# Layer 0 of a factorization tower: four of seven chunks as float32r high and low parts, written by GpSimd

## The diff under test

Chunks 1, 2, 4 and 5 of layer 0 are split, in every group but group 0. GpSimd copies the finished product to a float32r tile (high) and subtracts that from the product (low); TensorE then does three float32r matmuls (w0 high x high, w0 low x high, w0 high x low) where it did one float32 matmul. The split tiles are three slots, used in turn by four chunks, so the split into a slot waits for the matmuls that read it last. The high and low parts of w0 are written once, ahead of the loop. GpSimd's order within a group changes: it was products 0 to 2 and then the gathers with products between; it is products 0 to 3 with their splits, five gathers, products 4 to 6 with their splits, five gathers. The tiles h1 and h2 of the dense network become views of the first terms buffer.

```diff
+SPLIT_CHUNKS = (1, 2, 4, 5)
+SLOTS = 3
...
+        w0_high = sb("w0_high", [CHUNK_ROWS, len(SPLIT_CHUNKS), S], F32R)
+        w0_low = sb("w0_low", [CHUNK_ROWS, len(SPLIT_CHUNKS), S], F32R)
...
+        pair_high = [sb(f"pair_high{n}", [CHUNK_ROWS, GROUP], F32R) for n in range(SLOTS)]
+        pair_low = [sb(f"pair_low{n}", [CHUNK_ROWS, GROUP], F32R) for n in range(SLOTS)]
...
-        h1 = sb("h1", [P, TOP1 // P, ROWS])
-        h2 = sb("h2", [P, TOP2 // P, ROWS])
+        flat = terms[0][:, :, :].rearrange("p s t -> p (s t)")
+        h1 = flat[:, 0:TOP1 // P * ROWS].rearrange("p (m r) -> p m r", r=ROWS)
+        h2 = flat[:, TOP1 // P * ROWS:(TOP1 + TOP2) // P * ROWS].rearrange("p (m r) -> p m r", r=ROWS)
...
+            def split(n, g, c):
+                q, at = n * GROUPS + g, SPLIT_CHUNKS.index(c)
+                slot, k = at % SLOTS, rows_of(c)
+                if at >= SLOTS:
+                    pool.wait_ge(s_chunk, q * CHUNKS + (SPLIT_CHUNKS[at - SLOTS] + 1))
+                else:
+                    last = max(x for x in range(len(SPLIT_CHUNKS)) if x % SLOTS == slot)
+                    pool.wait_ge(s_chunk, (q - 1) * CHUNKS + (SPLIT_CHUNKS[last] + 1))
+                p = pairs[g % 2][0:k, c, :]
+                pool.wait_ge(s_prod, q * CHUNKS + (c + 1))
+                pool.sem_inc(s_carry_pool, 1)
+                nc.gpsimd.tensor_copy(pair_high[slot][0:k, :], p).then_inc(s_phigh, 1)
+                pool.wait_ge(s_phigh, (q - 1) * len(SPLIT_CHUNKS) + (at + 1))
+                nc.gpsimd.tensor_tensor(pair_low[slot][0:k, :], p, pair_high[slot][0:k, :], ALU.subtract)\
+                    .then_inc(s_plow, 1)
...
-                    for c in range(3):
+                    for c in range(CHUNKS):
...
                         products(nc.gpsimd, *group_of(n, g), c)
-                    for j in range(GATHERS):
-                        if j >= 2 and j % 2 == 0 and 2 + j // 2 < CHUNKS:
-                            products(nc.gpsimd, *group_of(n, g), 2 + j // 2)
-                        if mine:
-                            k = (g - 1) * GATHERS + j
-                            gather(g + 2, j, ids_block[:, k:k + 1])
+                        if c in SPLIT_CHUNKS:
+                            split(*group_of(n, g), c)
+                        if c == 3:
+                            gathers(range(5))
+                    gathers(range(5, GATHERS))
...
-                pe.wait_ge(s_prod, q * CHUNKS + (c + 1))
-                mm = nc.tensor.matmul(x1_ps[:, :], w0_pair[0:k, c, :], pairs[g % 2][0:k, c, :],
-                                      start=first, stop=last)
+                if c not in SPLIT_CHUNKS or isinstance(n, int) and n * GROUPS + g == 0:
+                    pe.wait_ge(s_prod, q * CHUNKS + (c + 1))
+                    mm = nc.tensor.matmul(x1_ps[:, :], w0_pair[0:k, c, :], pairs[g % 2][0:k, c, :],
+                                          start=first, stop=last)
+                else:
+                    at = SPLIT_CHUNKS.index(c)
+                    high, low = (x[at % SLOTS][0:k, :] for x in (pair_high, pair_low))
+                    pe.wait_ge(s_plow, (q - 1) * len(SPLIT_CHUNKS) + (at + 1))
+                    nc.tensor.matmul(x1_ps[:, :], w0_high[0:k, at, :], high, start=first, stop=False)
+                    nc.tensor.matmul(x1_ps[:, :], w0_low[0:k, at, :], high, start=False, stop=False)
+                    mm = nc.tensor.matmul(x1_ps[:, :], w0_high[0:k, at, :], low, start=False, stop=last)
...
+            act.wait_ge(s_w0, 2)
+            for h in range(2):
+                nc.scalar.copy(w0_high[:, 2 * h:2 * h + 2, :],
+                               w0_pair[:, SPLIT_CHUNKS[2 * h]:SPLIT_CHUNKS[2 * h] + 2, :]).then_inc(s_w0h, 1)
...
+            for h in range(2):
+                dve.wait_ge(s_w0h, h + 1)
+                nc.vector.tensor_tensor(w0_low[:, 2 * h:2 * h + 2, :],
+                                        w0_pair[:, SPLIT_CHUNKS[2 * h]:SPLIT_CHUNKS[2 * h] + 2, :],
+                                        w0_high[:, 2 * h:2 * h + 2, :], ALU.subtract).then_inc(s_w0l, 1)
```

More of the change, by code:

```diff
@@ L182, in dlrm_tower @@
         s_prod = sem("products_ready")
+        s_w0h = sem("w0_high_ready")
+        s_w0l = sem("w0_low_ready")
+        s_carry_pool = sem("carries_a_wait_of_pool")
+        s_phigh = sem("pair_high_ready")
+        s_plow = sem("pair_low_ready")
         s_chunk = sem("layer0_chunks_done")
@@ L353, in body, with gathers @@
                     mine = more or g == 1
-                    for c in range(3):
+                    def gathers(js):
+                        for j in js:
+                            if mine:
+                                k = (g - 1) * GATHERS + j
+                                gather(g + 2, j, ids_block[:, k:k + 1])
+                    for c in range(CHUNKS):
                         if g == 1 and c == 2:
@@ L503, in _ @@
             pe.wait_ge(s_w1l, SPLITS)
+            pe.wait_ge(s_w0l, 2)
             def tile_work(n, t, ahead):
```

## The computation

```python
e = jnp.stack([tbl_0[ids[:, 0]], ..., tbl_38[ids[:, 38]]], axis=1)      # 512 x 39 x 16
x0 = xk = e
for idx, s in enumerate([128, 128, 128]):
    w = weights[idx].reshape(39, fk, s)                                  # fk: 39, 128, 128
    out = jnp.einsum('bid,bjd,ijs->bsd', x0, xk, w) + biases[idx][None, :, None]
    outs.append(out)
    xk = out
z = jnp.sum(jnp.concatenate(outs[1:], axis=1), axis=-1)                  # 512 x 256
h = jnp.maximum(jnp.concatenate([z, dense_ctx], axis=1) @ W_top1 + b_top1, 0.0)
h = jnp.maximum(h @ W_top2 + b_top2, 0.0)
y = h @ W_top3
```

## Baseline

| | us |
|---|---|
| median of 3 runs | 700.32 |
| profiled execution, its own time | 701.3 |
| its span | 699.5 |
| TensorE matmuls busy (2746) | 658.2 |
| VectorE busy | 552.5 |
| ScalarE busy | 493.9 |
| GpSimd busy | 293.3 |
| share of the chain that ended last | PE 62%, DVE 24%, issue 8% |
| granted TensorE clock, mean | 0.99 |

### One profiled run, no edit

How to read it: one execution, slowest core, us unless ns; L and a number is a source line. 1 busy time by engine, 2 the same in 40 slices (tenths; PEclk the granted TensorE clock), 3 DMA queues, 4 the chain that set the end, 5 groups by cost and what they waited for, 6 DMA issues and landing times.

```text
span 699.5 us, 11519 instructions
## 1 busy us (share of the span) xinstructions
PE 658.2 (94%) x2746; PEld 475.6 (68%) x2746; DVE 552.5 (79%) x1335; ACT 493.9 (71%) x1597; POOL 293.3 (42%) x274
## 2 busy tenths in 40 slices
PE   0689999999999999999999999999999999999998
PEld 0257676776777677677777677676777777777547
DVE  2368989898966989898965989898975989899800
ACT  2147878787855878787855978787865878689621
POOL 6778887637280553627180462728140400000000
PEclk9999999999999999999999999999999999999879
DMA  6576504040400304040310404040310400000000
GB/s 208 130 223 202 165 4 125 5 122 6 119 8 8 118 4 123 4 122 6 93 33 3 123 4 122 5 122 5 82 40 0 123 0 1 1 1 0 1 0 1
DMA packets 56958, 43.06 MB, mean 62 GB/s; under 512 B 37205, under 2 KB 40138, under 8 KB 56773
## 3 DMA queue, kind: packets, MB, share of 16 engines
q1 hardware_dynamic: 51781, 41.21, 19.7%
q0 software_dynamic: 5120, 1.29, 2.3%
HBM read 40.54 MB, written 1.94 MB: 61 GB/s over the span
## 4 chain that ended last, share of the span: by engine, by line
PE 62%; DVE 24%; issue 8%; DMA 2%; POOL 1%; SPq 1%; DVEq 1%; ACT 0%
PE x_ps L394 13%; PE bank L422 12%; PE bank L424 12%; PE bank L423 12%; DVE x L706 11%; DVE chain L727 10%; PE g_ps L445 5%; PE g_ps L435 4%; POOL emb L340 1%; DVE terms L727 1%; PE bank L465 1%; PE bank L464 1%; PE bank L469 1%; PE turn_ps L379 1%; DVE chain L725 1%
## 5 line engine op out<-in xcount | busy, mean ns | idle before, releaser
L574 ACT ACTIVATE terms<-bank,x_tokens 128x128 f32<-128x128 f32 x1472 | 451.8, 509 | 126.2 <-PE bank L424 117.1
L422 PE MATMUL bank<-w_high,x_high 128*128 128x512 f32 (+1 forms) x640 | 297.6, 465 | 13.8 <-DVE chain L727 10.3
L424 PE MATMUL bank<-w_high,x_low 128*128 128x512 f32 (+1 forms) x640 | 248.7, 389 | 0.0
L423 PE MATMUL bank<-w_low,x_high 128*128 128x512 f32 (+1 forms) x640 | 248.4, 388 | 0.0
L727 DVE SCALAR_TENSOR_TENSOR chain<-bank,x_tokens,chain 128x128 f32<-128x128 f32 x768 | 218.6, 346 | 32.5 <-PE bank L424 32.1
L706 DVE TENSOR_REDUCE x<-terms 128x32 f32<-128x800 f32 x256 | 239.7, 980 | 0.0
L223 POOL TENSOR_TENSOR pairs<-pairs,firsts 117x512 f32<-117x512 f32 x90 | 115.7, 1298 | 223.2 <-DMA pairs<-x_scratch 221.9
L422 PEld LDWEIGHTS bank<-w_high,x_high 128*128 128x128 f32 x640 | 120.1, 188 | 74.7 <-DVE chain L727 30.9
L423 PEld LDWEIGHTS bank<-w_low,x_high 128*128 128x128 f32 x640 | 120.5, 188 | 38.4 <-issue 17.3
L340 POOL DMA_INDIRECT emb<-in_tables,ids_block x130 | 125.0, 962 | 30.0 <-issue 28.9
L424 PEld LDWEIGHTS bank<-w_high,x_low 128*128 128x128 f32 x640 | 120.0, 188 | 25.8
(11 more groups left out here) (45 smaller groups left out, 187.5 us busy)
## 6 DMA issues: line engine op xcount, KB each, us to landing
pairs<-x_scratch SPq DMA_DIRECT2D x96, 234.0 KB
firsts<-x_scratch SPq DMA_DIRECT2D x16, 234.0 KB
w<-in_w SPq DMA_DIRECT2D x4, 624.0 KB, 9.4
fields_twice<-x_scratch SPq DMA_DIRECT2D x32, 78.0 KB
pairs<-x_scratch SPq DMA_DIRECT2D x32, 78.0 KB
w<-in_w SPq DMA_DIRECT2D x1, 2496.0 KB, 11.0
emb<-in_tables,ids_block POOLq DMA_INDIRECT x130
x_scratch<-emb SPq DMA_DIRECT2D x16, 72.0 KB, 2.3
```

Source lines behind the costliest of these rows:

```text
L422: nc.tensor.matmul(ps, high, w1_high[:, ws], start=True, stop=False)
L423: nc.tensor.matmul(ps, high, w1_low[:, ws], start=False, stop=False)
L424: nc.tensor.matmul(ps, low, w1_high[:, ws], start=False, stop=True).then_inc(s_y, 1)
L574: ins = nc.scalar.activation(terms[t % 2][:, :, ACT_FIELDS.index(i)], bank[k % RING][:, S * r:S * (r + 1)], ACT.Copy, scale=x0_tokens[t // ...
```

## Forecast, written ahead of the run

TensorE was taken to bound the second and third tile of every group, VectorE the other two. 700.3 less 8.4 us (14 groups) plus 8.0 (group 1) is 699.9; predicted 699.5 us, range 693 to 707.

## Measured

New time over old: 0.9947, so faster.

The changed kernel takes 695.88 us (median of 20 runs, 691.32 to 699.91) against 699.81 us for the kernel before on the same chips (20 runs). The ratio is 0.9947, 95% interval 0.9921 to 0.9972: 3.7 us less, between 2.0 and 5.5.

The account below looks back on a forecast made before the run.

Parts of the forecast that it names:

- A split chunk holds TensorE 0.71 us instead of 0.85: Layer 0, second and third tile of groups 2 to 15: four shorter chunks give back 0.6 us a group, 8.4 us.
- VectorE's smaller wait: VectorE's wait for the first bank, 0.54 us against 1.55 in the other TensorE-bound tile; 0.6 us within or about it.
- Later groups don't wait for GpSimd: Groups after group 1: GpSimd's work for a group takes 32.5 us against a period of 37.4 us, so no wait.
- TensorE stands still about 8 us in group 1: Group 1, once: TensorE wants the sixth chunk at 62.10 us, GpSimd has it at 70.2; about 8 us lost.
- The nearly complete cancelling: Whole kernel: 8.4 us gained in groups 2 to 15 against 8.0 us lost at the start; 699.5 us predicted.
- the forecast's path: Group 1: GpSimd's six products (7.8), four splits (10.4) and five gathers (6.5 us) ahead of the sixth chunk's end.
- Copies of w0 and h1, h2 without effect: Before the first load, w0's copies fall in idle ScalarE and VectorE time; h1 and h2 in the terms buffer add no wait.

## Review

### Why the prediction was right in the outcome and wrong in one term

The kernel got 0.5% faster, clear of noise, where the forecast had nearly nothing (699.5 after 700.3 us). The main cause of the measured 0.5% is that two terms oppose each other, and the second is smaller than foreseen: TensorE's chunks are shorter, 8.35 us over 14 groups, and once, in group 1, GpSimd has the splits ready too late, 5.27 us. 8.35 less 5.27 is 3.1 us of the 3.7 measured (interval 2.0 to 5.5). Both terms were shown by runs: with float32 matmuls again and the splits kept the kernel took 1.0049 times the time of before, and with GpSimd's gathers moved behind its products, which takes nearly all of the lateness away (0.44 us are left in the trace), 0.9853 times, where the change as made gives 0.9947.

- *A split chunk holds TensorE 0.71 us instead of 0.85, and four of them give 0.6 us a group, because they all stand in tiles that TensorE bounds.* Right: 0.60 us a group. The forecast held the 0.6 us of a whole group against VectorE's smaller wait, 0.54 us; each of the two tiles needs only its own 0.3. The wait ahead of tile 3 fell from 0.54 to 0.29 us, so the slack would have done for more.
- *Later groups don't wait for GpSimd.* Right: in the whole run TensorE waited for a split twice, 3.8 us in all, both in group 1, and GpSimd's work for a group, where it ran without waiting, took 29.8 us (from the first product of group 2 at 74.08 to that of group 3 at 103.88) in a period of 36.75 us; 32.5 us were foreseen.
- *TensorE stands still about 8 us in group 1, because GpSimd has the sixth chunk ready at 70.2 us and TensorE wants it at 62.1.* This term was mis-sized: it measured 5.27 us. The four splits had been taken at 2.6 us each, two operations at the price of a multiplication. The conversion to float32r took 0.61 us and not 1.3, so a split took 2.1 us from product to product (59.91 to 63.28 less 1.29) and four splits 2.1 us less; the five gathers took 6.0 and not 6.5 us, and GpSimd began 1.1 us earlier in the profiled run (44.01 against 45.14), for which no cause was shown. The split of the sixth chunk was ready at 66.7 us.
- *What the forecast left out:* TensorE stood idle for 3.85 us, 0.79 at the third chunk and 3.06 at the fifth, and not at the sixth. Behind the wait of 3.06 us the granted clock was 0.50 from 63.3 to about 66.5 us, and the matmuls of that stretch took about 1.7 us longer. But this took the place of a wait: TensorE came to the sixth chunk at 67.06 us, 0.4 us after its split was ready, where by estimate it would have come at 65.6 at full clock and waited. So the forecast's path, GpSimd's work up to the sixth chunk's split, did set the loss, and the half clock added about 0.4 us. With float32 matmuls again and the splits kept, two executions at a mean clock of 1.000 (3.3 us at half clock in a span of 698 us would make it 0.998) still took 4.7 us more on average than two of before at 1.000.
- *The nearly complete cancelling, 699.5 us.* The time was 695.9. The loss in group 1 was 2.7 us smaller than foreseen; of the 4.0 us between the sum of 699.9 and the measured time, 0.5 is that the kernel before took 699.8 and not 700.3 us over more runs, and 0.8 lies within the interval of the measured difference.
- *Copies of w0 and h1, h2 without effect.* Right as far as the runs can tell: with these and the new order alone the kernel took 0.9993 times the time of before (interval 0.9958 to 1.0028), and in the trace its 14 groups took 549.36 us against 549.62.

The Trainium skill, page "GPSIMD Engine Reference", section "3.1 Elementwise — side-by-side cycle accounting", puts an operation of two inputs at about 2.6 cycles an element, and the best case of a tight loop at about 1.8, 768 ns for 512 elements. By that an operation of two inputs, as a multiplication is, costs more than the best case, and the trace agrees, with 1293 and 1299 ns. The copy, of one input, took 611 ns, which is below the page's best case; the measurement decides.

### What to carry to other kernels

Work added to a helper engine with idle time was free here in the steady state, where its load for a period stayed below the period (29.8 of 36.75 us), but the first period has no lead: sum up what that engine must do before each consumer's first use, by kind of operation, and put work without a near deadline (here ten gathers, 12.2 us) behind it. Moving these gathers was worth 4.8 us in the trace, more than half as much as the whole steady gain. Slower matmuls behind a wait of TensorE cost time only as far as no later wait takes them up: here about 0.4 of 1.7 us.

### What the runs showed of the hardware

TensorE's granted clock halved behind short waits. With the change as made it was 0.50, 1.2 GHz, for about 3.3 us from the end of a wait of 3.06 us. With float32 matmuls again and the splits kept it was 0.50 for about as long, from about 1.1 us after a wait of 2.32 us. The 512-column matmuls stood 0.43 us apart against 0.23. In that second kernel it was 0.50 also from 41 to 44 us, in the first tile, behind a wait of 1.8 us; the other four kernels had the same wait there and kept 1.00. The Trainium skill, "TensorE: Matmul & The Clock Gate", section "Wait — 56ns, not 53.3ns?", gives 426.7 ns from start to start at the low clock, and here the trace agrees with 0.43; for the high clock it gives 215.7 ns, where the float32r matmuls of this trace stand 0.23 us apart, and there the measurement decides.

The same happens at the end, in some executions only. In the dense network, the kernel before, timeline of TensorE (the matmuls of the third row take 1.59 us where those of the first take 0.88):

```profile
658.59 0.88 PE L464 MATMUL bank<-ctx_t,w_top1c 16*128 16x384 f32 x2 [1.10 <-DVE terms L727]
659.39 0.91 PE L465 MATMUL bank<-z,w_top 128*128 128x384 f32 x2
660.24 1.59 PE L464 MATMUL bank<-ctx_t,w_top1c 16*128 16x384 f32 x2
661.76 1.65 PE L465 MATMUL bank<-z,w_top 128*128 128x384 f32 x2
```

and the kernel with the order alone changed, same instructions:

```profile
657.62 0.88 PE L509 MATMUL bank<-ctx_t,w_top1c 16*128 16x384 f32 x2 [1.11 <-DVE terms L776]
658.43 0.91 PE L510 MATMUL bank<-z,w_top 128*128 128x384 f32 x2
659.28 0.91 PE L509 MATMUL bank<-ctx_t,w_top1c 16*128 16x384 f32 x2
660.11 0.91 PE L510 MATMUL bank<-z,w_top 128*128 128x384 f32 x2
```

After an equal wait of 1.1 us the first ran mostly at half clock (mean 0.57 over 660 to 676 us) and the second at full clock (1.00 over the same window), 48.94 against 43.76 us from the last tile to the end. The stretch behind the wait for the split can be spared too: the two executions with float32 matmuls again and the splits kept that ran at a mean clock of 1.000 have no room for it. Executions of the changed kernel spread accordingly: those with a mean granted clock of 0.985 or 0.988 took 696.4 to 699.9 us, those with 0.995 or more took 691.3 to 693.1. A difference of 3 us between two kernels is told only by medians of many runs, or by intervals of the trace that leave out the stretches at half clock. What decides whether the clock falls there was not tried.
